# Row scatters and gathers of a routed expert layer issued one at a time, with a second buffer of normalised rows

### What is the reference?

```python
x = x + ga * _L0_attn_ref(h, ...)                       # linear attention, 16 heads
h = _layernorm(x, axis=-1) * (1 + cb) + sb
xn = (h - mu) / jnp.sqrt(var + 1e-05) * gamma + beta
combine, idx = _top2_gate(xn, Wg)                       # two experts and two weights a row
def body(acc, params):
    w1, b1e, w2, b2e, g = params
    h = jax.nn.gelu(jnp.einsum('bnd,df->bnf', xn, w1) + b1e, approximate=True)
    y = jnp.einsum('bnf,fd->bnd', h, w2) + b2e
    return (acc + g[..., None] * y, None)
x = x + gb * (h + out)
x = x + ga * _L1_attn_ref(h, ...)                       # softmax attention, 8 heads
x = x + gb * _L1_ffn_ref(h, ...)                        # top-1 of eight 128x128 experts
```

### What was edited?

Each of the 16 scatters and 16 gathers of a pair becomes an item of the plan of its own. Before it is issued, GpSimd waits until all scatters and gathers issued so far have landed. The plan gives an item 1.3 us and puts 1.2 us between the landing-dependent neighbours; other GpSimd work may be ordered between them. The buffer z2 is doubled, so that a pair's normalised rows wait for the scatters of the pair before the last, and not for those of the last. To make room, the ring of gelu outputs goes from 8 tiles to 6. The plan has one more dependence for bxt on TensorE, and all orders are planned anew.

```diff
-HR = 8
+HR = 6
-op(DVE, "bn4", i, 0, 2.2, of(POOL, "bn3", i), ring(i, PE, "btr", i - 1), ring(i, POOL, "bsc", i - 1, 3, lag=2.5))
+op(DVE, "bn4", i, 0, 2.2, of(POOL, "bn3", i), ring(i, PE, "btr", i - 1), ring(i > 1, POOL, "bsc", i - 2, 2 * NT - 1, lag=2.5))
-for k in range(4):
-    op(POOL, "bsc", i, k, 5.1, of(DVE, "brk", i), ring(i > 1, PE, "bxt", i - 2, TG - 1))
+for k in range(2 * NT):
+    op(POOL, "bsc", i, k, 1.3, of(DVE, "brk", i), ring(i > 1, PE, "bxt", i - 2, TG - 1),
+       ring(k, POOL, "bsc", i, k - 1, lag=1.2))
-op(PE, "bxt", i, g, .6, of(SP, "bxl", i, g, lag=4.0), take="one")
+op(PE, "bxt", i, g, .6, of(SP, "bxl", i, g, lag=4.0),
+   ring(q > 1, PE, "bh", (q - 2) // TG, tiles_of((q - 2) % TG)[-1]), take="one")
-for k in range(4):
-    op(POOL, "bga", i, k, 5.1, of(SP, "byo", i, TG - 1, lag=3.5), ring(i, DVE, "bcb", i - 1))
+for k in range(2 * NT):
+    op(POOL, "bga", i, k, 1.3, of(SP, "byo", i, TG - 1, lag=3.5), ring(i, DVE, "bcb", i - 1),
+       ring(k, POOL, "bga", i, k - 1, lag=1.2))
...
-z2 = ab.take(NT, D)
+z2 = [ab.take(NT, D) for _ in range(2)]
...
+sent = []
+def landed():
+    for done in (sc_out, ga_in):
+        if sent.count(done):
+            p.wait_ge(done, 16 * sent.count(done))
...
-for x in range(4 * j, 4 * j + 4):
-    k, t = divmod(x, NT)
-    nc.gpsimd.indirect_dma_start(
-        xs[i % 2], bass.IndirectOffsetOnAxis(ap=posi[i][:, k, t:t + 1], axis=0),
-        z2[:, t, :], None).then_inc(sc_out, 16)
+k, t = divmod(j, NT)
+landed()
+nc.gpsimd.indirect_dma_start(
+    xs[i % 2], bass.IndirectOffsetOnAxis(ap=posi[i][:, k, t:t + 1], axis=0),
+    z2[i % 2][:, t, :], None).then_inc(sc_out, 16)
+sent.append(sc_out)
...
-        nc.gpsimd.indirect_dma_start(
-            yt[:, k, t, :], None, yd[i % 2],
-            bass.IndirectOffsetOnAxis(ap=posi[i][:, k, t:t + 1], axis=0)).then_inc(ga_in, 16)
+landed()
+nc.gpsimd.indirect_dma_start(
+    yt[:, k, t, :], None, yd[i % 2],
+    bass.IndirectOffsetOnAxis(ap=posi[i][:, k, t:t + 1], axis=0)).then_inc(ga_in, 16)
+sent.append(ga_in)
...
 if kind == "bn4":
     if i:
-        v.wait_ge(sc_out, 256 * i)
-    normalise("bn3", i, hb[i], z2, b_z)
+        v.wait_ge(b_tr, i)
+    if i >= 2:
+        v.wait_ge(sc_out, 256 * (i - 1))
+    normalise("bn3", i, hb[i], z2[i % 2], b_z)
```

More of the change, by code:

```diff
@@ L122, in plan @@
                 q = TG * i + g
-                op(SP, "bxl", i, g, .6, of(POOL, "bsc", i, 3, lag=3.0),
+                op(SP, "bxl", i, g, .6, of(POOL, "bsc", i, 2 * NT - 1, lag=3.0),
                    ring(q > 2, PE, "bxt", (q - 3) // TG, (q - 3) % TG))
-                op(PE, "bxt", i, g, .6, of(SP, "bxl", i, g, lag=4.0), take="one")
+                op(PE, "bxt", i, g, .6, of(SP, "bxl", i, g, lag=4.0),
+                   ring(q > 1, PE, "bh", (q - 2) // TG, tiles_of((q - 2) % TG)[-1]), take="one")
                 op(ACT, "bxt", i, g, .8, of(PE, "bxt", i, g),
@@ L137, in plan @@
                    ring(q > 1, SP, "byo", (q - 2) // TG, (q - 2) % TG, lag=3.5), give=("by", i, 4 * g))
-                op(SP, "byo", i, g, .6, of(ACT, "by", i, g), ring(i > 1, POOL, "bga", i - 2, 3, lag=3.0))
-        for k in range(4):
-            op(POOL, "bga", i, k, 5.1, of(SP, "byo", i, TG - 1, lag=3.5), ring(i, DVE, "bcb", i - 1))
-        op(DVE, "bcb", i, 0, 6.9, of(POOL, "bga", i, 3, lag=3.0))
+                op(SP, "byo", i, g, .6, of(ACT, "by", i, g), ring(i > 1, POOL, "bga", i - 2, 2 * NT - 1, lag=3.0))
+        for k in range(2 * NT):
+            op(POOL, "bga", i, k, 1.3, of(SP, "byo", i, TG - 1, lag=3.5), ring(i, DVE, "bcb", i - 1),
+               ring(k, POOL, "bga", i, k - 1, lag=1.2))
+        op(DVE, "bcb", i, 0, 6.9, of(POOL, "bga", i, 2 * NT - 1, lag=3.0))
     for p in range(PAIRS):
@@ L1260, in _ @@
                     for t in range(NT):
-                        last = nc.tensor.transpose(ps[:, P * t:P * t + P], z2[:, t, :], identf[:, :])
+                        last = nc.tensor.transpose(ps[:, P * t:P * t + P], z2[i % 2][:, t, :], identf[:, :])
                     last.then_inc(b_tr, 1)
```

### What did one profiled run look like?

One profiled execution on the slowest core, in us unless ns is written; L12 is line 12 of the kernel. 1 busy time (PEld: TensorE's weight loads), 2 busy tenths in 40 slices (PEclk: granted clock), 3 DMA queues, 4 the chain that ended last, 5 costly groups with the idle time before them and its releaser, 6 DMA issues.

```text
span 856.8 us, 12301 instructions
## 1 busy us (share of the span) xinstructions
PE 684.3 (80%) x3802; PEld 433.4 (51%) x3802; DVE 473.7 (55%) x1042; ACT 388.0 (45%) x854; POOL 383.6 (45%) x500
## 2 busy tenths in 40 slices
PE   3544857799999999929879989678986979999481
PEld 2443746698899898828633653123222333334140
DVE  3728456550312655066665435687868657855742
ACT  1403124348944565514485767426654733544000
POOL 7406157717057466738322206127015015655946
PEclk9866559779999999978998989879999989999867
DMA  9570053447788788897922633416324150011011
GB/s 210 124 211 0 2 154 90 121 129 234 215 258 249 235 250 237 266 269 210 260 83 94 121 104 75 76 39 116 59 56 77 40 77 2 4 28 25 0 24 24
DMA packets 96455, 103.83 MB, mean 121 GB/s; under 512 B 17020, under 2 KB 67672, under 8 KB 94856
## 3 DMA queue, kind: packets, MB, share of 16 engines
q1 hardware_dynamic: 87416, 93.41, 41.3%
q0 software_dynamic: 4096, 8.40, 3.3%
q10 hardware_dynamic: 4880, 1.26, 1.1%
HBM read 80.42 MB, written 25.84 MB: 124 GB/s over the span
## 4 chain that ended last, share of the span: by engine, by line
PE 52%; DVE 12%; SPq 9%; DMA 9%; ACT 9%; POOL 5%; issue 4%; ACTq 0%; POOLq 0%; DVEq 0%
PE PS L1300 9%; PE PS L1290 7%; PE PS L1350 6%; PE PS L1340 6%; DMA stk<-mT 4%; PE PS L1380 4%; PE PS L1325 4%; PE PS L1298 3%; DVE mxs L1121 3%; ACT bufa L869 2%; SPq L523 2%; DMA bufb<-first_weights 2%; DVE bufb L933 2%; POOL bufb L725 2%; SPq L522 1%
## 5 line engine op out<-in xcount | busy, mean ns | idle before, releaser
L1121 DVE TENSOR_REDUCE mxs<-PS 128x2 f32<-128x1024 f32 x128 | 152.7, 1220 | 89.0 <-PE PS L1325 88.6
L869 ACT ACTIVATE bufa<-PS 128x512 f32<-128x512 f32 x256 | 136.6, 605 | 113.3 <-PE PS L1340 72.1
L819 ACT ACTIVATE bufb<-PS,bufb 128x128 f32<-128x128 f32 x368 | 103.1, 375 | 79.9 <-PE PS L1290 78.1
L1340 PE MATMUL PS<-stk 108*128 108x512 bf16 x256 | 91.7, 423 | 28.7 <-DMA stk<-mT 19.4
L1300 PE MATMUL PS<-bufb 128*128 128x128 f32 x736 | 111.8, 297 | 0.0
L1290 PE MATMUL PS<-bufb 128*128 128x128 f32 x736 | 100.8, 286 | 5.7 <-DMA bufb<-first_weights 5.2
L700 POOL DMA_INDIRECT bufb<-slots_out,bufb x64 | 61.4, 959 | 89.6 <-issue 50.4
L1290 PEld LDWEIGHTS PS<-bufb 128*128 128x128 f32 x736 | 94.2, 201 | 13.0 <-issue 9.2
L1300 PEld LDWEIGHTS PS<-bufb 128*128 128x128 f32 x736 | 93.6, 199 | 11.6 <-issue 1.1
L689 POOL DMA_INDIRECT slots_in<-bufb x64 | 62.1, 971 | 60.3 <-DVE bufb L1071 42.0
L1325 PE MATMUL PS<-stk 96*128 96x512 bf16 x256 | 79.8, 401 | 7.4 <-DVE mxs L1121 5.4
(11 more groups left out here) (228 smaller groups left out, 974.6 us busy)
## 6 DMA issues: line engine op xcount, KB each, us to landing
bufb<-first_weights SPq DMA_DIRECT2D x92, 258.0 KB, 2.9
bufb<-second_weights SPq DMA_DIRECT2D x92, 256.0 KB
stk<-split SPq DMA_DIRECT2D x56, 128.0 KB, 7.7
split<-terms SPq DMA_DIRECT2D x8, 768.0 KB, 4.0
bufb<-slots_in SPq DMA_DIRECT2D x20, 256.0 KB, 4.0
slots_out<-bufb SPq DMA_DIRECT2D x20, 256.0 KB
stk<-split SPq DMA_DIRECT2D x8, 384.0 KB, 4.8
slots_in<-stk SPq DMA_DIRECT2D x2, 1472.0 KB, 11.6
```

What stands on the lines that cost most here:

```text
L819: last = nc.scalar.activation(hs[:, n % HR, fc, :], ps[:, P * fc:P * fc + P], ACT.Gelu_apprx_tanh, bias=w1s[:, n % WR, F + fc:F + fc + 1])
L869: nc.scalar.activation(probs[:, i % PR, j, :], psum("s2", i, j), ACT.Exp, scale=DH1 ** -0.5)\
L1121: nc.vector.tensor_reduce(mxs[:, gr % 2, 2 * j:2 * j + 2, h], psum("s1", i, j).rearrange("p (c n) -> p c n", c=2), axis=AX.X, op=ALU.max)\
L1340: nc.tensor.matmul(ps, kst[b % 2][0:KM, h, P * c:P * c + P], qst[b % 2][0:KM, h, :], start=True, stop=True).then_inc(c_s2x, 1)
```

### What were the times without the change?

| | us |
|---|---|
| median of 3 runs | 850.49 |
| lowest, highest | 848.9, 860.77 |
| profiled execution, its own time | 858.55 |
| its span | 856.8 |

### What was predicted before the run?

The prediction took TensorE to bound the kernel from about 200 to 350 us, with the supply of rows counting behind that. Its terms were 850 + 10 + 30 - 5, about 886 us, range 848 to 940.

### Did it help?

Run time went up by 17.5%.

The changed kernel takes 1007.3 us against 857.2 us for the kernel before, medians of 10 runs each: a ratio of 1.175, 95% interval 1.170 to 1.180, slower by 150 us. Both kernels issue the same 3,802 matmuls and the same 128 row transfers. In the profiled executions TensorE's idle time grew by 116 us (172.5 to 289.0), and its busy time for those matmuls by 36 (684.3 to 719.9), at a lower granted clock (0.81 in place of 0.875 over the run).

A forecast was written before the change was run, and what follows sets the result against it.

The forecast's parts named there:

- The direction and the source of the delay: Whole kernel: slower by over 2% at chance 0.70, as awaited transfers lengthen GpSimd's sets and delay work on TensorE.
- The step without load: One awaited scatter on GpSimd: 0.96 plus 1.3 us and a little for the wait, some 2.4 us, 38 us for 16.
- The step under load: One awaited gather on GpSimd with weight loads on the queues: 3 to 3.5 us, about 50 us for 16.
- the growth of the sets: GpSimd's six sets of 16, scatters 1 to 3 and gathers 0 to 2: about 300 us in place of 120.
- the share on the path: Longer sets from the second pair's scatter on: +30 us on the path, as softmax work can fill part of the delay.
- The first pair's gathers: Opening of the softmax stage: the first gather comes 20 to 50 us later.
- The delay of the first pair's scatter: Before the first expert tiles: up to 18 us of delay, partly filled by attention work, +10 us on the path.
- The gain from routing a pair ahead: Behind 350 us: the second buffer gives back some 5 us of TensorE's idle time.

### Why was the prediction wrong?

The time was put at 886 us, 36 more than before, with a range up to 940; it is 1007.3, 150 more than before. The main cause of the 150 us is the wait for landing ahead of each row transfer. Without those waits, all else as in the change, the kernel was 1.5% slower than before in place of 17.5%; with the waits alone, in the old order, it was 25.5% slower.

**The direction and the source of the delay held.** The prediction said that awaited transfers would make GpSimd's sets of 16 at least twice as long, and that work on TensorE would come later for it.

**The step without load was right.** It was put at about 2.4 us for a scatter; the trace has 2.49 (0.96 to issue and 1.53 waited). The Trainium skill, DMA: Bandwidth & Descriptors, section "Anatomy of one DMA — SWDGE (gpsimd) path", puts a DMA issued by GpSimd at 2.0 us plus its bytes over 436 GB/s; the estimate by it for 64 KB is 2.15 us. The scatter in this trace, from its start to the start of the next, is 0.3 us above it, and a gather, with 2.28 us waited and 0.97 to issue, 1.1 us above.

**The step under load was a little too small, and the growth of the sets right.** The step was put at 3 to 3.5 us; the mean over the whole kernel is 3.7 (2.75 waited and 0.99 to issue). The six sets of 16 from the second pair's scatters to the third pair's gathers were put at 300 us in place of 120, counting the transfers alone, so 180 us more. With the other work between them they took 400 us (191.8 to 592.3) in place of 223 (192.6 to 415.6), 177 us more.

**The step that failed is the share on the path: "of this I put +30 us on the path".** It took softmax and expert work to fill TensorE while GpSimd was behind. They did not: each engine of this kernel works its list in order, and what waited stood ahead of what could run. The first pair's gathers, put 20 to 50 us later, began 52 us later (293.1 against 240.6) and ended 99 us later, and the first transposed rows of the softmax stage came 148 us later (482.1 against 333.8), nearly the whole loss: of the 177 us by which the sets grew, the prediction kept 30 on the path. Two waits of TensorE in that stretch, 28 and 50 us, came by routes that the prediction did not name: the SyncE queue stood 29 us at the reload of scattered rows with the stores of other tiles behind it, and a norm of under 4 us stood on GpSimd behind 21 awaited transfers. Together they are 78 us, against 116 us by which TensorE's whole idle time grew. Its busy time for the same matmuls grew by another 36 us, at a lower granted clock (0.69 in place of 0.93 in the worst 100 us). No run parts these terms.

**The delay of the first pair's scatter was mis-sized too; its "+10 us" on the path stays open.** The scatter ended 55 us later (188.8 against 133.6), not up to 18, because the new order put other GpSimd work, attention's and the norms', between the transfers, and some of that waited for VectorE. But without any waits the last of these scatters came 47 us later all the same, and that kernel was only 1.5% slower. So this is not the main term, and what it costs on the path was not measured by itself.

**The gain from routing a pair ahead, "some 5 us", depends on where it is measured.** The two buffers and the ring of 6, with the transfers in groups of four and without waits, gave a ratio of 1.0007 (0.997 to 1.004), so no gain. With the waits, the whole change was 61 us faster than the waits alone in the old order; which share of that is the buffer's, the single items' or the added dependence's on TensorE was not tried.

**The scale is not additive.** Waits on scatters alone cost 3.7 points over the kernel with none, on gathers alone 5.1, all together, with scatters and gathers waiting for each other too, 16.0. The time that GpSimd waited does not explain it: 102 and 138 us in the first two, 241 in all, and 283 with everything. With 286 us waited in the order of before the loss was 25.5%, with 277 in an order planned with longer steps 14.7%. The likely reason is slack: GpSimd was busy 47 and 64 of 100 us in the stretches of 200 to 400 us before, so one kind of wait largely fits beside it and both do not. The runs show the numbers; that reason is argued from them. Why the single-item order without waits stays 1.5% (0.2 to 2.7) behind was not parted either.

### What carries over to other kernels?

Where each transfer is awaited on the engine that issues it, adding up the waits is not enough: here 277 to 286 us of them cost from 14.7 to 25.5%, by the order of the work. Look for what is ordered behind them, first for small urgent pieces on that engine and for queues that need the whole set: here one norm of under 4 us and one reload stopped TensorE for 50 and 28 us with work ready behind. Do not count on other work to fill the time when each engine works its list in order. A semaphore for each buffer keeps a pair's count exact with several transfers in flight: here that cost 1.5% (0.2 to 2.7) with the new order and nothing measurable with the old groups, where awaiting each transfer cost 17.5 and 25.5%.

### What did the runs show of the hardware?

A gather of 64 KB from DRAM into SBUF is waited for longer than a scatter of 64 KB from SBUF to DRAM: 2.28 against 1.53 us behind the end of its issue, in the least disturbed places. The Trainium skill (DMA: Bandwidth & Descriptors, "Anatomy of one DMA — SWDGE (gpsimd) path") says that the wait for completion can be surprisingly long "especially when the write target is HBM"; for these indirect transfers of 512-byte rows the whole wait is the longer one when DRAM is read, and the measurement decides. That wait also holds the reading and moving of the rows, which no run here parts from the completion.
